# Two transformer layers' halves on eight cores: loading two short vectors first, and a second layer taken by row tile

**Trace summary.** The page is one execution under the profiler, slowest core; times in us unless marked ns, Lnnn a source line. Parts: engine busy times, 40 slices in busy tenths (PEclk is TensorE's granted clock), DMA queues, the critical chain, the costliest instruction groups (busy, mean ns, idle before and its releaser), DMA issues.

```text
span 67.4 us, 1666 instructions; the slowest of 8 cores (65.9 to 67.4 us)
## 1 busy us (share of the span) xinstructions
PE 61.2 (91%) x612; PEld 51.3 (76%) x612; DVE 45.0 (67%) x126; ACT 42.8 (63%) x94; POOL 30.3 (45%) x72
## 2 busy tenths in 40 slices
PE   2996799999988999999999999999999999999900
PEld 2764787997757679896769998978988889898700
DVE  1684287759679979479958797687997974405140
ACT  0293235899969999929359994667878898700000
POOL 6953079673581000002007700688867899740000
PEclk9999999999999999999999999999999999999999
DMA  0859899999500000000000000000000000002222
GB/s 0 195 127 207 220 308 340 349 311 359 184 24 5 0 0 10 5 0 0 10 0 0 5 0 0 0 10 0 0 0 0 0 0 0 0 0 69 96 84 72
DMA packets 4038, 5.04 MB, mean 75 GB/s; under 512 B 702, under 2 KB 3518, under 8 KB 4030
## 3 DMA queue, kind: packets, MB, share of 16 engines
q1 hardware_dynamic: 3536, 4.74, 23.2%
q10 hardware_dynamic: 494, 0.20, 1.1%
HBM read 4.41 MB, written 0.52 MB: 73 GB/s over the span
## 4 chain that ended last, share of the span: by engine, by line
PE 78%; DMA 8%; DVE 6%; ACTq 2%; issue 1%; DVEq 1%
PE Q L419 16%; PE K L433 8%; DMA small_sb<-in_small 8%; DVE nmax L798 5%; PE E L419 5%; PE K L369 5%; PE Q L313 3%; PE Q L339 3%; PE E L244 3%; PE K L187 3%; PE Q L244 3%; PE K L388 3%; PE Q L369 2%; PE Q L433 2%; PE Q L220 2%; PE E L220 2%
## 5 line engine op out<-in xcount | busy, mean ns | idle before, releaser
L1076 POOL TENSOR_TENSOR h_s<-h,h_s 128x256 f16<-128x256 f32 x16 | 12.0, 763 | 2.1 <-ACT h_s L627 2.0
L419 PE MATMUL Q<-x_tr,ffn_q 128*128 128x256 f16 x96 | 11.5, 273 | 0.0
L419 PEld LDWEIGHTS Q<-x_tr,ffn_q 128*128 128x128 f16 x96 | 9.4, 98 | 1.1
L865 DVE SCALAR_TENSOR_TENSOR ffn_q<-ffn_raw,fhalf,ffn_sign 128x1024 f16<-128x1024 f32 x6 | 8.5, 1415 | 0.0
L621 ACT ACTIVATE ha<-Q,silu_scale 128x256 f32<-128x256 f32 x12 | 5.7, 474 | 2.6 <-PE Q L419 2.1
L876 DVE SCALAR_TENSOR_TENSOR h<-ha,h_down,Q 128x256 f32<-128x256 f32 x12 | 5.5, 475 | 2.6 <-ACT ha L621 2.4
L433 PE MATMUL K<-ffn_q,h_s 128*128 128x256 f16 x48 | 6.7, 273 | 0.0
L627 ACT CAST h_s<-h 128x256 f16<-128x256 f32 x16 | 6.2, 397 | 0.5 <-DVE h L876 0.5
L612 ACT ACTIVATE ffn_sign<-ffn_raw,fhalf 128x2048 f16<-128x2048 f32 x3 | 6.0, 2009 | 0.2 <-DVE fhalf L844 0.2
L1071 POOL TENSOR_TENSOR nm<-nmax,nm 128x16 bf16<-128x16 f32 x4 | 0.8, 220 | 11.3 <-DVE nm L806 11.2
L798 DVE TENSOR_REDUCE nmax<-Q 128x16 f32<-128x1024 f32 x4 | 4.8, 1220 | 1.6 <-PE Q L313 1.6
(11 more groups left out here) (172 smaller groups left out, 138.3 us busy)
## 6 DMA issues: line engine op xcount, KB each, us to landing
ffn_raw<-in_wu SPq DMA_DIRECT2D x1, 1024.0 KB, 9.0
ffn_raw<-in_wg SPq DMA_DIRECT2D x1, 1024.0 KB, 11.1
ffn_raw<-in_wd SPq DMA_DIRECT2D x1, 1024.0 KB, 14.2
out<-y SPq DMA_DIRECT2D x4, 128.0 KB, 2.2
x_sb<-in_x SPq DMA_DIRECT2D x1, 256.0 KB, 6.1
w_sb<-in_wq SPq DMA_DIRECT2D x1, 256.0 KB, 6.6
wo_sb<-in_wo SPq DMA_DIRECT2D x1, 256.0 KB, 13.9
x_sb<-in_x SPq DMA_DIRECT2D x1, 128.0 KB, 2.6
```

The lines of the kernel that those rows point to most:

```text
L419: last = mm(o[:, u * L:(u + 1) * L], ffn_q[:, u, c * FE + e * P:c * FE + (e + 1) * P], x2_tr[:, b, c, s, :], start=(c + s == 0), stop=(c + ...
L865: v.scalar_tensor_tensor(ffn_q[:, n, s], ffn_raw[:, n, s], fhalf[:, n:n + 1], ffn_sign[:, n, s], ALU.is_gt, ALU.min).then_inc(S[f"f_q{n}"], 1)
L1076: g.tensor_tensor(h_s[:, b, e, 1, :], h32[:, n % NHB, :], h_s[:, b, e, 0, :], ALU.subtract).then_inc(S[f"h_lo{b}"], 1)
```

**Old kernel.**

| | before |
| --- | --- |
| time, median of 3 | 69.78 us (69.69 to 70.05) |
| time of the profiled execution | 69.23 us |
| its span, slowest core | 67.4 us |
| spans of the eight cores | 65.9 to 67.4 us |
| granted TensorE clock | 1.0 on seven cores, 0.993 on one |
| busy: TensorE matmul | 61.2 us (91%) |
| busy: VectorE | 45.0 us (67%) |
| busy: ScalarE | 42.8 us (63%) |
| busy: GpSimd | 30.3 us (45%) |
| chain that ended last, by engine | PE 78%, DMA 8%, DVE 6% |

**Reference program.**

```python
# x: (16, 256, 256) float32; D = 256, 16 heads of 16, 4 key heads, K_SEL = 64
h = layernorm(x)
imp = (gelu(h @ W1 + b1) @ W2 + b2)[..., 0]          # importance of each token
idx = sort(top_k(imp, K_SEL))                        # 64 tokens become keys
k, v = split(take(h, idx) @ Wkv);  k = rope(k, idx)
q = rope(h @ Wq, 0..255)
scores = where(idx > query position, -1e9, q k^T * 0.25)
attn = softmax(scores) * sigmoid(imp[idx])
x = x + (attn @ v) @ Wo
h = layernorm(x)
up, gate = h @ ternary(W_up)^T, h @ ternary(W_gate)^T   # 1024 hidden columns
x = x + (silu(up) * gate) @ ternary(W_down)^T
# ternary(w): scale = mean|w|, clip(round(w / scale), -1, 1) * scale
```

**Patch.**

- ScalarE's queue: the load of `small` is issued first; then x's second tile of sequence 0 and w1.
- TensorE: `importance_weights` stands ahead of `x_transpose(0, 1)`. The two `query_transpose` of sequence 1 stand ahead of `max_transpose(0)`. Fillers behind the warm-up are 42 in place of 38; 17 of them, 13 before, in front of `max_transpose(0)`.
- Layer 2 of sequence 1: `down(1, e)` is split into `down_tile(0, e)` and `down_tile(1, e)`, all blocks of row tile 0 before those of row tile 1; some of row tile 0's stand between the last `up_gate` calls.
- VectorE, ScalarE, GpSimd: a few neighbouring calls change places.

```diff
--- before.py
+++ after.py
@@ -420,25 +420,38 @@
                                       x2_tr[:, b, c, s, :], start=(c + s == 0), stop=(c + s == NC))
                 last.then_inc(S[f"ug_done{b}"], 1)
 
-            def down(b, e):
+            def down(e):
                 if e == 0:
-                    if b == 0:
-                        pe.wait_ge(S["f_q2"], NC)
-                    pe.wait_ge(S[f"x2_hi{b}"], NT)
-                    pe.wait_ge(S[f"x2_lo{b}"], NT)
-                pe.wait_ge(S[f"h_hi{b}"], e + 1)
-                pe.wait_ge(S[f"h_lo{b}"], e + 1)
+                    pe.wait_ge(S["f_q2"], NC)
+                    pe.wait_ge(S["x2_hi0"], NT)
+                    pe.wait_ge(S["x2_lo0"], NT)
+                pe.wait_ge(S["h_hi0"], e + 1)
+                pe.wait_ge(S["h_lo0"], e + 1)
                 for t in tiles:
                     for s in range(2):
-                        last = mm(ps_y[b][t], h_s[:, b, e, s, t * P:(t + 1) * P], ffn_q[:, 2, e * D:(e + 1) * D],
-                                  start=(e + s == 0 and (b == 1 or t == 0)), stop=(e + s == NE), skip_group_check=(b == 0))
+                        last = mm(ps_y[0][t], h_s[:, 0, e, s, t * P:(t + 1) * P], ffn_q[:, 2, e * D:(e + 1) * D],
+                                  start=(e + s + t == 0), stop=(e + s == NE), skip_group_check=True)
                     if e == NE - 1:
-                        last.then_inc(S[f"y_done{b}"], 1)
+                        last.then_inc(S["y_done0"], 1)
+
+            def down_tile(t, e):
+
+                if t + e == 0:
+                    pe.wait_ge(S["x2_hi1"], NT)
+                    pe.wait_ge(S["x2_lo1"], NT)
+                if t == 0:
+                    pe.wait_ge(S["h_hi1"], e + 1)
+                    pe.wait_ge(S["h_lo1"], e + 1)
+                for s in range(2):
+                    last = mm(ps_y[1][t], h_s[:, 1, e, s, t * P:(t + 1) * P], ffn_q[:, 2, e * D:(e + 1) * D],
+                              start=(e + s == 0), stop=(e + s == NE))
+                if e == NE - 1:
+                    last.then_inc(S["y_done1"], 1)
 
             warm_up(14)
             x_transpose(0, 0, busy=8)
-            x_transpose(0, 1, busy=3)
             importance_weights()
+            x_transpose(0, 1, busy=2)
             keys_values_hidden(0, 0)
             keys_values_hidden(0, 1)
             queries(0, 0)
@@ -454,15 +467,15 @@
             gather(0)
             queries(1, 1)
             scores_by_query(0)
+            query_transpose(1, 0)
             importance_row(1)
-            ffn_totals(0, 2, busy=3)
-            query_transpose(1, 0, busy=1)
-            max_transpose(0, busy=13)
+            ffn_totals(0, 2)
+            query_transpose(1, 1, busy=3)
+            max_transpose(0, busy=17)
             scores_by_key(0)
             subtract_maxima(0)
-            gather(1)
-            query_transpose(1, 1, busy=4)
-            attend(0, 0, 0)
+            gather(1, busy=1)
+            attend(0, 0, 0, busy=5)
             attend(0, 0, 1)
             attend(0, 0, 2)
             attend(0, 0, 3)
@@ -474,8 +487,8 @@
             ffn_totals(2, 3)
             attend(0, 1, 3)
             scores_by_key(1)
+            out_transpose(0, 1)
             max_transpose(1)
-            out_transpose(0, 1)
             out_project(0, 0)
             subtract_maxima(1)
             out_project(0, 1)
@@ -483,8 +496,8 @@
             attend(1, 0, 1)
             attend(1, 0, 2)
             attend(1, 0, 3)
-            x2_transpose(0, 0, busy=1)
-            attend(1, 1, 0, busy=1)
+            x2_transpose(0, 0)
+            attend(1, 1, 0, busy=2)
             x2_transpose(0, 1)
             out_transpose(1, 0)
             attend(1, 1, 1)
@@ -508,25 +521,33 @@
             up_gate(1, 2)
             up_gate(1, 3)
             up_gate(1, 4)
-            down(0, 0)
             up_gate(1, 5)
+            down_tile(0, 0)
             up_gate(1, 6)
             up_gate(1, 7)
-            down(0, 1)
-            down(0, 2)
-            down(0, 3)
-            down(0, 4)
-            down(0, 5)
-            down(0, 6)
-            down(0, 7)
-            down(1, 0)
-            down(1, 1)
-            down(1, 2)
-            down(1, 3)
-            down(1, 4)
-            down(1, 5)
-            down(1, 6)
-            down(1, 7)
+            down_tile(0, 1)
+            down_tile(0, 2)
+            down(0)
+            down_tile(0, 3)
+            down_tile(0, 4)
+            down(1)
+            down(2)
+            down(3)
+            down(4)
+            down(5)
+            down(6)
+            down(7)
+            down_tile(0, 5)
+            down_tile(0, 6)
+            down_tile(0, 7)
+            down_tile(1, 0)
+            down_tile(1, 1)
+            down_tile(1, 2)
+            down_tile(1, 3)
+            down_tile(1, 4)
+            down_tile(1, 5)
+            down_tile(1, 6)
+            down_tile(1, 7)
 
 
         @block.scalar
@@ -626,16 +647,16 @@
                 act.wait_ge(S[f"h_set{b}"], e + 1)
                 cp(h_s[:, b, e, 0, :], h32[:, n % NHB, :]).then_inc(S[f"h_hi{b}"], 1)
 
+            act.wait_ge(S["small_zero"], 1)
+            load(small_sb[0:XH, :], small, "small_in")
             load(x_sb[:, 1, :], xv[0, :, 1], "x_in01")
             load(w_sb[:, :, QKV:WALL], w1.rearrange("(p c) n -> p c n", c=NC), "wkv_in")
-            act.wait_ge(S["small_zero"], 1)
-            load(small_sb[0:XH, :], small, "small_in")
             warm_table(0, ACT.Gelu)
             earlier_tokens(0)
             earlier_tokens(1)
             x_copy(0, 0)
+            importance_weight_copy()
             x_copy(0, 1)
-            importance_weight_copy()
             gelu(0, 0)
             gelu(0, 1)
             gate_tanh(0)
@@ -652,8 +673,8 @@
             query_copy(0, 1)
             value_copy(1, 0)
             ffn_abs_sum(1)
+            value_copy(1, 1)
             gate_tanh(1)
-            value_copy(1, 1)
             rank_sign(1, 0)
             rank_sign(1, 1)
             ffn_sign_of(0)
@@ -676,8 +697,8 @@
             exps(1, 3)
             ffn_sign_of(2)
             x2_high(0, 0)
+            out_copy(1, 0)
             x2_high(0, 1)
-            out_copy(1, 0)
             warm_table(2, ACT.Silu)
             silu(0, 0)
             out_copy(1, 1)
@@ -698,16 +719,16 @@
             hidden_high(0, 5)
             silu(1, 0)
             hidden_high(0, 6)
+            hidden_high(0, 7)
             silu(1, 1)
-            hidden_high(0, 7)
             hidden_high(1, 0)
             silu(1, 2)
             silu(1, 3)
             hidden_high(1, 1)
+            silu(1, 4)
             hidden_high(1, 2)
-            silu(1, 4)
+            silu(1, 5)
             hidden_high(1, 3)
-            silu(1, 5)
             hidden_high(1, 4)
             silu(1, 6)
             hidden_high(1, 5)
@@ -922,14 +943,14 @@
             importance(1, 1)
             maxima(0, 0)
             ffn_thresholds(0, 2)
+            max_parts(0, 0)
             maxima(0, 1)
-            max_parts(0, 0)
             max_parts(0, 1)
             rank_equal(1, 0)
             rank_equal(1, 1)
             pick_keys(1, 0)
+            pick_keys(1, 1)
             hidden_scales()
-            pick_keys(1, 1)
             ffn_ternary(0, 0)
             key_block(1)
             value_block(1)
@@ -938,9 +959,9 @@
             maxima(1, 0)
             maxima(1, 1)
             max_parts(1, 0)
-            ffn_thresholds(2, 3)
             max_parts(1, 1)
             normalise(0, 1)
+            ffn_thresholds(2, 3)
             ffn_ternary(1, 0)
             residual(0, 0)
             residual(0, 1)
@@ -954,8 +975,8 @@
             hidden(0, 0)
             hidden(0, 1)
             residual(1, 1)
+            x2_low(1, 0)
             hidden(0, 2)
-            x2_low(1, 0)
             hidden(0, 3)
             ffn_ternary(2, 0)
             hidden(0, 4)
@@ -1089,19 +1110,19 @@
             inverse_std1(0, 1)
             minus_mean1(1, 0)
             inverse_std1(1, 0)
+            norm1_pool(1, 0)
             minus_mean1(1, 1)
-            norm1_pool(1, 0)
             inverse_std1(1, 1)
             norm1_pool(1, 1)
+            rotate_first_half(0, 0)
             rotate_second_half(0, 0)
-            rotate_first_half(0, 0)
             gated_values(0)
             rotate_first_half(0, 1)
             rotate_second_half(0, 1)
+            rotate_first_half(1, 0)
             rotate_second_half(1, 0)
-            rotate_first_half(1, 0)
+            rotate_second_half(1, 1)
             rotate_first_half(1, 1)
-            rotate_second_half(1, 1)
             gated_values(1)
             max_low(0, 0)
             max_low(0, 1)
@@ -1118,8 +1139,8 @@
             norm2_pool(1, 0)
             hidden_low(0, 0)
             hidden_low(0, 1)
+            minus_mean2(1, 1)
             inverse_std2(1, 1)
-            minus_mean2(1, 1)
             norm2_pool(1, 1)
             hidden_low(0, 2)
```

**After the run.** Change in run time: +1.9%.

| | before | after |
| --- | --- | --- |
| time, median of 4 each, measured together | 69.91 us (69.69 to 70.5) | 71.17 us (71.05 to 71.62) |
| ratio, with 95% interval | | 1.019 (1.011 to 1.027) |
| profiled execution: time; span | 69.23 us; 67.4 us | 71.14 us; 69.4 us |
| granted TensorE clock, lowest core | 0.993 | 0.973 |

The change made the kernel slower by 1.9%, where 0.8% faster was forecast. A ratio here compares only executions that were not some per cent longer than the fastest of the same kernel, so it can differ a little from the quotient of the two medians. The profiled execution of the kernel before, 69.23 us, is faster than the four timed beside the changed kernel, so the two traces lie 2.0 us of span apart where the medians lie 1.3 us apart. The head of the page after, of the slowest core: busy time, then the span in 40 slices of 1.73 us.

What follows compares the result with a forecast made beforehand. TensorE was taken to bound the kernel, with 78% of the span in the chain of waits. Gains of 0.25 + 0.1 + 0.25 = 0.6 us off 69.78 us, less a little for chance, gave 69.25 us, range 68.7 to 69.85.

Steps and rivals of the forecast that it cites:

- The start: From launch to the first keys product: that product starts some 0.4 us earlier, of which 0.25 us was counted as gain.
- The case that the prediction made for the other side: At the loads and fillers: x and w1 land over 1 us later, four extra fillers overrun; about 70.2 us, slower 0.09.
- w1: Last in ScalarE's queue: issued about 0.6 us later, taking its 4.7 us, it lands at 6.5 to 7.1 us.
- The early short vectors: Ahead of the first keys product: loaded first they land early, and their 0.41 us product moves into an earlier gap.
- GpSimd's normalised tile for sequence 1: Before sequence 1's transpose: the tile, ending at 10.29 us, limits the gain; taking the other tile's mean out gives 0.2 us.
- The middle: Around the maxima's transpose: earlier split, filler overrun and moved transpose together give net 0.1 us.
- The overrun of the 17 fillers: Ahead of the maxima's transpose: fillers need about 1.85 us from 20.41 us and overrun the gap by 0.2 us.
- The 0.2 us from the moved transpose: Around the maxima's transpose: moving the transpose of sequence 1's queries into the gap frees about 0.2 us later.
- Layer 2 by row tile: At the end: last y starts near 64.05 us instead of 64.28 us, the store finds its queue free; 0.25 us.
- the main rival: Stated for the follow-up with the start put back: fillers, reordered calls or row tiles cost it, 70.5 us or more.

**Why the prediction was wrong.**

The main cause of the 1.9%: the short vectors, loaded first, push x's second tile back in ScalarE's queue. It is issued at 1.60 us in place of 0.80 us and lands at 6.2 us in place of 3.6 us on the slowest core. VectorE takes this tile's statistics before it normalises the first one, so TensorE stands still for up to 2.3 us ahead of its first transpose, and on some cores its granted clock halves for the work behind that wait. The three reordered loads alone, put into the kernel before, made it 2.9% slower; with the start put back alone the rest of the change took 69.37 us against 69.36 us.

- The start, forecast as 0.25 us gained by the short vectors landing early and a first keys product 0.4 us sooner: this is the step that failed. It followed w1 and the short vectors through the new order and left out the third load of the same queue, x's second tile, which was at its head. The case that the prediction made for the other side named x's landing over 1 us late, at 70.2 us, but the sum had no term for it. The tile landed 2.6 us later, the first keys product started 1.4 us later (9.03 us, before 7.61 us), and on the slowest core the loss was 2.4 us up to the first maximum.
- The size of it: that case, too, missed what a wait does to the clock. With the wait filled by 16 more fillers the loads stayed as late, and the slowest core's span fell from 69.2 to 69.8 us to 68.2 to 68.4 us. So of the 2.0 us of span between the two traces, about 1.2 us is the halved clock and the rest the lateness. This split holds for these executions only: in one with nothing but the three loads reordered, two cores at 0.996 and 0.997 were as slow, at 69.1 and 69.0 us, as one at 0.974.
- w1, forecast to land at 6.5 to 7.1 us with its time from issue to landing kept at 4.7 us: it was issued 0.74 us later, took 6.3 us and landed at 8.3 us. A duration from a trace was carried to another place in the queue, and it does not keep there. With x first, then the vectors, then w1, it took up to 7.0 us, TensorE waited for it on six cores, and the kernel was 1.2% slower than before.
- The early short vectors themselves: right, no core waited for them any more. Before, the slowest core waited 0.6 us for them; that was all the waiting there was to save.
- GpSimd's normalised tile for sequence 1 as the limit of the gain, forecast 0.2 us earlier by one instruction fewer ahead of it: the step was worth less than 0.1 us. That instruction had stood in a gap of 0.18 us, and without it the gap is 0.11 us; from the start of the tile's statistics to the tile's end it is 2.19 us by the median of the cores with the start put back, before 2.21 us.
- The middle, forecast as 0.1 us gained: it lost 0.33 us between the first maximum and layer 2 (10.44 and 12.49 us in place of 10.19 and 12.41 us). The overrun of the 17 fillers was foreseen and is there, 0.14 us net; they took 2.03 us and not the forecast 1.85 us, which the 1.59 us of the 13 fillers before did not support. The 0.2 us from the moved transpose were not, as the sum ignored that fillers took its place: 6 where 4 had stood.
- Layer 2 by row tile, forecast as 0.25 us gained: right. The new order of layer 2 alone measured 0.29 us (ratio 0.996, interval 0.993 to 0.999): 0.19 us up to the last y, the rest behind it. In the changed kernel the middle gives it back, which is why the rest of the change nets to nothing.

Against the main rival, that fillers and reordered calls cost the time: with the start put back all of them stay but one filler and two calls of the start itself, and the ratio is 1.001 (0.997 to 1.005).

What stays open is why a later issue makes a transfer slower. With all three loads held to 1.75 us and nothing ahead, x's second tile took 3.65 us by the median of the cores, before 2.95 us. A late tile lands close to the keys' weights of the other queue: in the changed kernel on core 4 at 6.24 us, those at 1.24 + 4.9 = 6.1 us. The Trainium skill, "DMA: Bandwidth & Descriptors", section on queues, rings and completion order, says that SyncE's and ScalarE's queues each have rings on the same 16 engines, and that each engine takes turns between the rings. The two landings fit that, but no run here took the other queue's loads away.

**What to carry to other kernels.**

When a load is moved to the front of a queue, list every load that moves back and follow each to its first consumer: here a tile of 128 KB paid for 0.5 KB. Ask of every wait of TensorE that grows near the start not only how long it is but what clock the work behind it gets; here the clock was more than half of the 2 us of span lost. Of a change with many parts, time the parts alone: one that is worth 0.3 us was hidden under two that cost more.

**What the runs showed of the hardware.**

- Nearly equal waits gave different clocks. In the changed kernel cores that stood still for 1.96 and 2.34 us ahead of the first transpose fell to half, cores with 1.35 to 1.49 us did not; in the kernel with the load order alone a core with 1.66 us fell and two with 1.54 us did not. On one core with all three loads late, two waits of 0.51 and 1.03 us, with 1.3 us of work between them, came before the fall, while a core with 1.30 and 1.12 us kept its clock. So the wait's length alone does not decide it. As the slowest of eight cores sets the time, a drop on any one core costs the full price: in the trace with the load order alone one core fell, and it spans 69.6 us where the next spans 67.7 us.
- The time from issue to landing of a 64 KB load (w1) moved from 3.6 to 6.3 us before to 5.8 to 6.9 us in the changed kernel, with its issue only 0.74 us later and the same bytes in all.
